# A transformer layer on eight cores: scores before turned blocks, longer down runs, attention output loaded by head, value weights in their own buffers

**Profile.** The page is one execution under the profiler, slowest core; times in us unless marked ns, Lnnn a source line. Parts: engine busy times, 40 slices in busy tenths (PEclk is TensorE's granted clock), DMA queues, the critical chain, the costliest instruction groups (busy, mean ns, idle before and its releaser), DMA issues.

```text
span 3564.8 us, 58293 instructions; the slowest of 8 cores (3544.7 to 3564.8 us)
## 1 busy us (share of the span) xinstructions
PE 3387.9 (95%) x18080; PEld 1649.5 (46%) x18080; DVE 1959.5 (55%) x3702; ACT 1387.6 (39%) x2088; POOL 316.1 (9%) x580
## 2 busy tenths in 40 slices
PE   5999999999999999999997999999989999999799
PEld 3444444444444444444443555555545554555344
DVE  6687665555665555565563545555545454554233
ACT  5312333333333333323331445454535454545121
POOL 1100011111111100000000000000000000000111
PEclk9999999999999999999998999999999999999899
DMA  8344434434344433323327443434393333333864
GB/s 281 107 135 136 119 107 154 145 123 148 123 154 154 149 110 117 104 107 119 112 98 259 152 131 113 138 117 125 106 305 116 125 107 123 109 122 122 245 218 168
DMA packets 142026, 508.34 MB, mean 143 GB/s; under 512 B 20544, under 2 KB 28752, under 8 KB 133536
## 3 DMA queue, kind: packets, MB, share of 16 engines
q1 hardware_dynamic: 106560, 398.50, 34.6%
q0 software_dynamic: 35168, 106.12, 8.4%
HBM read 416.46 MB, written 88.08 MB: 142 GB/s over the span
## 4 chain that ended last, share of the span: by engine, by line
PE 85%; DMA 5%; issue 4%; ACT 3%; DVE 2%; SPq 1%; ACTq 0%; DVEq 0%; POOL 0%; POOLq 0%
PE psum L975 49%; PE psum L1050 19%; PE psum L1072 6%; PE psum L1012 4%; PE psum L997 3%; PE psum L1023 3%; DMA sti<-dw 2%; ACT E_r L887 1%; DVE mxp L747 1%; DMA sti<-gw 1%; DMA x_r<-x 1%; PE psum L934 1%; ACT ET L896 1%; DMA stf<-wv 1%; DMA YT<-y_scr 1%
## 5 line engine op out<-in xcount | busy, mean ns | idle before, releaser
L975 PE MATMUL psum<-T,wS 128*128 128x512 f16 x3552 | 791.6, 379 | 3.7 <-ACT Xc L846 3.6
L896 ACT CAST ET<-psum 128x512 f16<-128x512 f32 (+3 forms) x640 | 333.4, 521 | 670.1 <-PE psum L1012 670.0
L1050 PE MATMUL psum<-hE,Wd 128*128 128x512 bf16 x2048 | 558.8, 381 | 19.7 <-ACT dst L872 19.6
L1050 PE MATMUL psum<-hO,Wd 128*128 128x512 bf16 x2048 | 561.4, 382 | 0.0
L975 PEld LDWEIGHTS psum<-T,wS 128*128 128x128 f16 x3552 | 347.1, 98 | 424.1 <-issue 6.8
L975 PE MATMUL psum<-B,wA 128*128 128x512 f16 x2368 | 535.2, 379 | 0.0
L747 DVE TENSOR_REDUCE mxp<-psum 128x1 f32<-128x512 f32 (+3 forms) x576 | 323.9, 618 | 288.2 <-PE psum L997 275.3
L975 PEld LDWEIGHTS psum<-B,wA 128*128 128x128 f16 x2368 | 231.7, 98 | 279.4
L855 ACT ACTIVATE sil<-C_r,gs_c 128x512 bf16<-128x512 f32 x256 | 184.6, 722 | 431.8 <-DVE C_r L698 173.5
L887 ACT ACTIVATE E_r<-psum,nm 128x128 f16<-128x128 f32 (+15 forms) x256 | 299.7, 1171 | 32.9 <-DVE nm L751 24.7
L676 DVE TENSOR_TENSOR R<-psum,Xc 128x512 f32<-128x512 f32 x148 | 99.8, 689 | 384.2 <-PE psum L975 195.6
(11 more groups left out here) (95 smaller groups left out, 2991.7 us busy)
## 6 DMA issues: line engine op xcount, KB each, us to landing
sti<-dw SPq DMA_DIRECT2D x256, 512.0 KB, 3.6
sti<-gw SPq DMA_DIRECT2D x128, 512.0 KB, 6.0
sti<-uw SPq DMA_DIRECT2D x128, 512.0 KB, 5.7
h_scr<-h_r POOLq DMA_DIRECT2D x256, 128.0 KB, 2.2
stf<-wqk SPq DMA_DIRECT2D x40, 512.0 KB, 5.1
x_r<-x SPq DMA_DIRECT2D x16, 1024.0 KB, 9.8
wpf<-wp SPq DMA_DIRECT2D x32, 512.0 KB, 5.0
hE<-h_scr SPq DMA_DIRECT2D x16, 1024.0 KB, 13.8
```

The lines of the kernel that those rows point to most:

```text
L896: e.copy(ET[r.unit % 2][:].rearrange("p (b h q) -> p b h q", b=16, h=2) [:, 4 * c:4 * c + nbk, r.h, :], bank(4, 0, 128 * nbk).rearrange("p ...
L975: mm = e.matmul(bank(pbank(n, pi, g)), w[LEFT[pi]][:, k * 128:(k + 1) * 128], RIGHT[pi][:, g * 4096 + k * 512:g * 4096 + k * 512 + 512], s ...
L1050: mm = e.matmul(bank(6 + b), Wd[p % 4][:, (k % 8) * 128:(k % 8) * 128 + 128], hb[b][:, k * 512:(k + 1) * 512], start=(k == 0), stop=(k == 63))
```

**Starting point.**

| what | us |
| --- | --- |
| median of 3 runs (lowest to highest) | 3564.69 (3564.42 to 3568.26) |
| profiled execution, its own time | 3566.35 |
| its span on the slowest core | 3564.8 |
| TensorE busy | 3387.9 (95%) |
| VectorE busy | 1959.5 (55%) |
| ScalarE busy | 1387.6 (39%) |

**Reference program.**

```python
# per batch element: x is 2048 x 2048 (tokens x channels)
xn = layernorm(x)
# attention: 16 query heads, 4 key/value heads, head size 128, RoPE, causal
Q, K, V = xn @ Wq.T, xn @ Wk.T, xn @ Wv.T        # Q, K then rotated
out = softmax(mask(Q @ K.T / sqrt(128))) @ V
s = out @ Wp.T
# FFN with integer weights, 8192 hidden: W = (w - 128) * scale[:, None]
h = silu(xn @ Wg.T) * (xn @ Wu.T)
g = silu(h @ Wd.T)
return x + s * g
```

**Patch.** It has four parts.

1. In the tick of a row's first turned chunk, the scores of a following row (S, and MX with it) now stand before that chunk, and they wait for the exponential of the row that holds their banks by an explicit wait. The first two score sets move from tick 0 to ticks 10 and 14.
2. The down projection works through 8 k-tiles of one token chunk (4 ticks) before it turns to the other; it was 4 k-tiles (2 ticks). The first chunk's group ends at tick 59 of 64; it was 61.
3. `YT` is loaded as 16 whole heads of 512 KB; it was 16 slices of 128 KB for the first quarter of the tokens, and then three quarters of 2 MB each. Two of the `Wp` loads move behind `YT`.
4. The eight value-weight pieces have eight buffers, and are issued on SyncE's queue behind the first two tiles of x; they had four buffers, and were issued on GpSimd's queue when tile 2 of x was in. Their casts come in tiles 1 and 2 (four each; it was two each in tiles 2 to 5), and the values follow the transposes by 3 tiles; it was 5.

```diff
     for k in range(2):
-        put(pe, 0, ("S", k, 0))
-        put(dve, 0, ("MX", k, 0))
-    put(act, 0, ("EX", 0, 0))
+        put(pe, 10 + 4 * k, ("S", k, 0))
+        put(dve, 10 + 4 * k, ("MX", k, 0))
+    put(act, 10, ("EX", 0, 0))
     for r in ROWS:
         n, b = r.n, base[r.n]
         put(dve, b - 1, ("DG", n, 0))
+        for k in (n + 1, n + 2):
+            if 2 <= k < 256 and scores_after(k) == n:
+                put(pe, b, ("S", k, 0))
+                put(dve, b, ("MX", k, 0))
         for c in range(r.nc):
             put(pe, b + turn_at[r.nc][c], ("T", n, c))
-            if c == 0:
-                for k in (n + 1, n + 2):
-                    if 2 <= k < 256 and scores_after(k) == n:
-                        put(pe, b, ("S", k, 0))
-                        put(dve, b, ("MX", k, 0))
...
+    wvf = [at(f"wvf{i}", 1024, F32, RX + 4 * KB * i) for i in range(VP)]
...
-        for tt in range(10):
+        load_x(0)
+        load_x(1)
+        for q in range(VP):
+            e.dma_start(wvf[q][:], wv_d[q]).then_inc(wv_in[q], 16)
+        for tt in range(2, 10):
             load_x(tt)
...
-            e.dma_start(YT[:, hd * T:hd * T + 512], y_scr[hd][:, 0:512]).then_inc(yt_in[hd], 16)
-
-        def load_yt(ch):
-            for i in range(4):
-                e.dma_start(YT[:, 4 * i * T:4 * (i + 1) * T].rearrange("p (h t) -> p h t", h=4)
-                            [:, :, ch * 512:(ch + 1) * 512],
-                            y_scr[4 * i:4 * i + 4, :, ch * 512:(ch + 1) * 512].rearrange("h p t -> p h t")
-                            ).then_inc(ytc_in[ch], 16)
+            e.dma_start(YT[:, hd * T:(hd + 1) * T], y_scr[hd]).then_inc(yt_in[hd], 16)
...
-        for oc in range(4):
-            load_wp(oc)
-        for hd in range(16):
-            load_yt0(hd)
-        load_yt(1)
+        load_wp(0)
+        for hd in range(10):
+            load_yt(hd)
+        load_wp(1)
+        for hd in range(10, 16):
+            load_yt(hd)
         load_d(0)
+        load_d(1)
         load_xt(0)
-        load_d(1)
         load_xt(1)
-        load_yt(2)
-        load_yt(3)
+        load_wp(2)
+        load_wp(3)
...
-            if 2 <= tt < 6:
-                cast_v(2 * tt - 4)
-                cast_v(2 * tt - 3)
-            if tt >= 7:
-                v_evac(tt - 7)
+            if 1 <= tt < 3:
+                for q in range(4):
+                    cast_v(4 * tt - 4 + q)
+            if tt >= 5:
+                v_evac(tt - 5)
...
             transposes(tt)
-            if tt >= 5:
-                values(tt - 5)
-        for tt in range(NT - 5, NT):
+            if tt >= 3:
+                values(tt - 3)
+        for tt in range(NT - 3, NT):
             values(tt)
...
+            ge(e, ex_a, scores_after(n) + 1)
             q = Qb[r.head % 4][:, r.tt * 128:r.tt * 128 + 128]
...
-            b, half = (tk % 4) // 2, tk % 2
+            b = (tk % 8) // 4
...
-            if tk in (0, 2) and gi > 0:
+            if tk in (0, 4) and gi > 0:
                 e.wait_ge(d_ev, 2 * (gi - 1) + b + 1)
...
-                k = 4 * (tk // 4) + 2 * half + i
+                k = 8 * (tk // 8) + 2 * (tk % 4) + i
                 mm = e.matmul(bank(6 + b), Wd[p % 4][:, (k % 8) * 128:(k % 8) * 128 + 128],
                               hb[b][:, k * 512:(k + 1) * 512], start=(k == 0), stop=(k == 63))
-            if tk == 61:
+            if tk == 59:
                 mm.then_inc(dn_grp, 1)
```

More of the change, by code:

```diff
@@ L250, in build_program @@
     st_in = [sem(f"st_in{i}") for i in range(4)]
-    wv_in = [sem(f"wv_in{i}") for i in range(4)]
+    wv_in = [sem(f"wv_in{i}") for i in range(VP)]
     cast_a, cast_d = sem("cast_a"), sem("cast_d")
@@ L278, in build_program @@
     yt_in = [sem(f"yt_in{i}") for i in range(16)]
-    ytc_in = [sem(f"ytc_in{i}") for i in range(4)]
     dT_in = [sem(f"dT_in{i}") for i in range(4)]
@@ L382, in load_wp, with load_yt @@
             e.dma_start(Wp[oc % 4][:], wp_scr[oc]).then_inc(wpt_in[oc % 4], 16)
-        def load_yt0(hd):
+        def load_yt(hd):
             e.wait_ge(pe_dn, 248 + hd // 2 + 1)
@@ L437, in gpsimd_program @@
         e.dma_start(idh[:], idh_d).then_inc(idh_in, 16)
[L438 to L442, removed]
         e.dma_start(idb[:], idb_d).then_inc(const_in, 16)
@@ L781, in cast_v @@
         def cast_v(q):
-            e.wait_ge(wv_in[q % 4], 16 * (q // 4 + 1))
-            e.copy(Wv[:, q * 1024:(q + 1) * 1024], st_f[q % 4][:]).then_inc(cast_a, 1)
+            e.wait_ge(wv_in[q], 16)
+            e.copy(Wv[:, q * 1024:(q + 1) * 1024], wvf[q][:]).then_inc(cast_a, 1)
         def cast_piece(n, i):
@@ L835, in scalar_program @@
             cast_piece(0, i)
-        for tt in range(NT - 7, NT):
+        for tt in range(NT - 5, NT):
             v_evac(tt)
@@ L1043, in tensor_program @@
                 e.wait_ge(cast_d, p + 1)
-            if tk in (0, 2) and gi > 0:
+            if tk in (0, 4) and gi > 0:
                 e.wait_ge(d_ev, 2 * (gi - 1) + b + 1)
-            if gi in (0, 16) and tk % 8 in (0, 2):
+            if gi in (0, 16) and tk % 4 == 0:
                 e.wait_ge(h_in[b][tk // 8], 16 * (th + 1))
             for i in range(2):
-                k = 4 * (tk // 4) + 2 * half + i
+                k = 8 * (tk // 8) + 2 * (tk % 4) + i
                 mm = e.matmul(bank(6 + b), Wd[p % 4][:, (k % 8) * 128:(k % 8) * 128 + 128],
                               hb[b][:, k * 512:(k + 1) * 512], start=(k == 0), stop=(k == 63))
-            if tk == 61:
+            if tk == 59:
                 mm.then_inc(dn_grp, 1)
@@ L1066, in tensor_program @@
                 e.wait_ge(wpt_in[oc % 4], 16 * (oc // 4 + 1))
-            if k < 8 and k % 2 == 0 and ch > 0:
-                e.wait_ge(ytc_in[ch], 64)
             for d in range(16):
```

**Effect.** Faster: a run takes 0.61% less time than it did.

Over 20 runs each, the changed kernel takes 3561.09 us in the median (lowest 3535.62) and the kernel before 3566.03 us (lowest 3562.93). The ratio is 0.9939, with a 95% interval of 0.9916 to 0.9963: about 22 us faster (13 to 30 us by that interval), where 55 us were forecast (from 3564.69 to 3510) and 3485 to 3538 us was the range. The profiled execution took 3537.83 us, and 9 of the 20 runs lie at 3535.6 to 3538.4 us, at the edge of the range.

A forecast was written before the change was run, and what follows sets the result against it. TensorE, busy 95% of the span, was taken to bound the kernel. Terms 14 + 24 + 3 + 18 + 2 made 61 us; allowing for a next limit, the likeliest time was 3510 us, range 3485 to 3538.

The forecast's parts named there:

- Start, forecast 14 us: Before the block products: early weight loads bring the last norm about 7 us forward; shorter lag takes 7 us off the tail.
- the same bytes must still arrive: At the start: the reason given for expecting the last norm only about 7 us earlier from issuing the value weights early.
- Entry to attention, forecast 0: Down matmuls cover the 10.7 us wait for Q, but TensorE waits longer for the first diagonal, behind a down-weight load.
- forecast 24 us for the scores: In attention: scores fill the 36.7 us of diagonal waits but still wait for the exponential, so two thirds counted, 24 us.
- the likely next limit: Whole kernel: something usually meets the next limit, ScalarE's copies above all; sum of 61 us, likeliest case 3510 us.
- Down runs, forecast 3 us: In attention with the down projection: only 3 us counted of the 19.6 us TensorE waits on the evacuation.
- The doubt in the forecast: On the down evacuation: ScalarE's own order often sets the wait, not the end of the down group; 3 us counted.
- End, forecast 20 us: Output projection: 18 us of the 21.8 us attention-output wait, some 4 us left, plus 2 us for the lower clock.
- The other side: Attention: scores delay turned chunks and copies 0.6 us in 128 long rows, 77 us, giving about 3605 us; slower 0.03.

The follow-up runs named there:

- run 15: Not a label, but words of "the fastest run 15 us slower": the changed kernel with only the attention-output loads put back; fastest 3550.67 us, ratio 0.9974 to the kernel before.

**Why the prediction was wrong.**

The forecast was 3510 us with a range of 3485 to 3538, from a sum of 61 us. The kernel gained 22 us by the ratio of its runs, and in the two traces 27 us in the mean of the cores and 28.5 on the slowest. The direction was right, the size was half. The main cause of the gain is the loading of the attention output by whole heads, which lets the bytes move while TensorE still has down matmuls: it takes the output projection from 251.0 to 235.9 us, and with only those loads and their order put back it is 250.0 us again and the fastest run 15 us slower. The second cause is the scores in front of the turned chunk, 12 us. Two steps failed. The start was to give 14 us and gave none, because the early weight loads held back x; and the scores were to give 24 us in attention and gave 12, because a wait of 23.5 us in front of the second chunks, for ScalarE's copy of the first, was given no term.

**Start, forecast 14 us, measured 0 (125.2 to 125.5 us).** The forecast had two halves: the last norm 7 us earlier, because the weights are issued early, and two value products (7 us) fewer in the tail. The first half had the wrong sign. Eight weight loads of 512 KB now stand in front of tile 2 of x in one queue; the norm of that tile starts at 36.5 us where it was 21.6, and the last norm at 107.0 us where it was 98.8, 8.3 us later. With the weights behind four tiles the first block product starts 5.3 us earlier (120.2 us). The step that failed is "the same bytes must still arrive". The norms go by which bytes come first, and a late norm also keeps bytes from moving: x has four buffers, so the load of tile 6 waits for the norm of tile 2. Between 40 and 50 us the DMA engines are 54% busy where they were 99%, and by 60 us 15.9 MB have moved where it was 17.9. It is no matter of a faster queue: the Trainium skill ("DMA: Bandwidth & Descriptors", section "Issuing engines are not separate DMA queues") says that DMAs issued from any engine run on the same 16 DMA engines and interleave. The trace agrees: 322 GB/s between 20 and 30 us with x and the weights in two queues before, 338 GB/s with both in one. The shorter lag was not run alone. The value products that end the chain take 10.5 us where they took 17.4, so its half came as forecast, as far as the two traces show: 8.3 us lost less 6.9 gives 1.4, and the slowest cores have 125.2 and 126.5 us.

**Entry to attention, forecast 0, measured +0.1 us.** Right, and the chain in the trace bears out the reason, which no run put to the test: the first diagonal stands in VectorE's order behind the cast of down weights whose load (31.6 us) is queued behind the hidden values. The wait for Q of 10.7 us went away, and TensorE waited 8.1 us for hidden values and 13.0 us for the first diagonal instead.

**Attention, forecast 24 us for the scores, measured 12.** The term was right for the wait that it counted: without the first diagonal, the listed waits for the diagonal fell from 36.7 to 13.3 us, and the wait in front of the fourth chunks of long rows fell from 21.4 to 12.5 on top. What the forecast lacked is the new wait. The scores used to lie between the first and the second chunk and hid the copy of the first one on ScalarE; now only 0.86 us of down matmuls do, and each of the 128 long rows loses 0.18 us, 23.5 us in all. Moving the chunks behind the first by one or two ticks took that wait to 0.4 us, the third chunks' from 5.8 to 0.4, and the stage from 1345.4 to 1326.1 us. Some 9 us more are lost in front of the other matmuls of the stage; what brought those was not tried. The forecast named ScalarE's copies as the likely next limit, but took only 6 us off the sum for everything of that kind.

**Down runs, forecast 3 us, measured 0.** With runs of four k-tiles put back the best run is at 3535.75 us (3535.62 with runs of eight), and the wait for the evacuation was 19.6 us before and is 21.4 with either length. The doubt in the forecast (ScalarE's own order sets that wait) fits this and should have taken the whole term.

**End, forecast 20 us, measured 15 in the mean and 17.6 on the slowest cores.** Of the 17.6, 16.3 are waits for the attention output (forecast 18) and 1.2 are matmuls that ran at the lower clock behind the longest wait (forecast 2; counted from their starts, they cost 3.5 us before and 2.3 after). Before the change the granted clock was 0.50 from 3336 to 3353 us, and the longest wait ended at 3348. The forecast left 4 us of waiting; the trace shows 5.2. It took its 21.8 us from the slowest core, and other cores had less to lose: core 0 waited 14.3 us for these loads before the change.

**The other side.** The case for slower (the scores push every turned chunk and copy back by 0.6 us, 77 us in all) did not come, but its mechanism did at under a third of the size: 0.18 us a row.

**What to carry to other kernels.**

When an operation moves in front of another, ask what it covered where it stood: here the scores hid a 0.58 us copy between two matmuls that share a bank, and moving them without moving the next chunk gave 23 of the 43 us that other chunks had gained back. Loads into a buffer that frees piece by piece are best cut along the pieces as they come free, so that the bytes move while the engine still has work (DMA 42% busy before, 81% after, in the last 30 us of the stage ahead). Here the 4 MB of weights put in front of the third of sixteen pieces of x delayed the last piece's use by 8.3 us, though the weights themselves were ready early.

**What the runs showed of the hardware.**

- A wait of TensorE that is shorter than the overlap of its matmuls isn't in the list of waits. A 512-column matmul is shown as 0.38 us long and the next starts 0.216 us behind it, so 0.16 us of each wait is hidden. In attention the listed waits fell by 28 us and the time by 12. Counted from the starts of all matmuls, the lost time in that stage was 132.7 us before and 120.8 after, which agrees with the 12 us that the stages give on those cores.
- In one execution of the kernel with the weights behind four tiles and the later casts, two cores of one die had a granted clock of 0.81 from 51 to 210 us and two from 117 to 276 us, between the two levels of 1.2 and 2.4 GHz. In it the 512-column matmuls start 0.263 us apart, where it is 0.216 on the other die. The block products of these cores took 1804 to 1821 us and those of the other die 1789 to 1792 us. With what falls in the start, the loss is of the size by which several runs of the changed kernel stand above 3537 us; those runs left no trace, so that it is the same thing is not shown.
- Such runs (cores with a mean clock of 0.982 to 0.986) came more often with the changed start than before: 13 of 40 runs of the changed kernel and its variants against 2 of 39 of the kernel before (one of these, 3591.82 us, known by its time alone), leaving out the runs that were over 1.5% longer. This raises the median of the changed kernel by about 24 us over its best runs. The one trace has the stretches begin at 51 and 117 us, in the stage with the value weights; what brings them on stays open.
